# A hybrid Mamba, mixture-of-experts and state-space block: another order of the front, and weights in two loads

### What does this kernel compute?

```python
h = _rmsnorm(x, norm_w)                       # x is the layer norm of the input
xc, z = jnp.split(h @ in_proj_w.T, 2, axis=-1)
xc = _silu(causal_conv(xc, conv_w) + conv_b)  # 4 taps, 256 x 256 weights each
A = -jnp.exp(A_log)
dBC = xc @ x_proj_w.T
delta, Bm, Cm = dBC[..., :64], dBC[..., 64:80], dBC[..., 80:]
delta = _softplus(delta @ dt_proj_w.T + dt_proj_b)
deltaA = jnp.exp(delta[..., None] * A)
BX = (delta * xc)[..., None] * Bm[:, :, None, :]
_, hs = jax.lax.associative_scan(_scan_combine, (deltaA, BX), axis=1)
y = jnp.einsum('blhn,bln->blh', hs, Cm) + D * xc
return x + y * _silu(z) @ out_proj_w.T
```

### Which lines change?

The convolution weights get the layout [partition, k, tap, column] and are loaded by k, with a semaphore each. There are 10 warm-up matmuls in place of 13. The norm signals each tile of 128 tokens, and the transposes go tile by tile. On VectorE the argument of the softplus is made between the second and the third operation of the split of B and C; the pass that stored the unclipped argument is gone, and the step size is made by channel group in one operation that reads PSUM, adds the bias and takes the max. ScalarE's softplus is done by channel group. ScalarE's first Silu stands ahead of the squares of the state-space weights, its copy of the second half's transposes (`take_hT(1)`) behind the softplus, and `take_second_xc` behind the second pair of decays. On TensorE the second half's input projection stands behind Z and two B broadcasts.

```diff
-    WARM_UP = 13
+    WARM_UP = 10
-            sp.dma_start(w_conv[:], w["conv_w"]).then_inc(s_wc, 16)
+            for k in range(KD):
+                sp.dma_start(w_conv[:, k], w["conv_w"][k]).then_inc(s_wc[k], 16)
@@ transposes
-                pe.wait_ge(s_h, h + 1)
-                for k in range(KD):
-                    for t in range(TB):
+                for t in range(TB):
+                    pe.wait_ge(s_h, TB * h + t + 1)
+                    for k in range(KD):
@@ in_proj
                 if use == Z and h == 1:
-                    pe.wait_ge(s_raw, 1)
+                    pe.wait_ge(s_delta, KD)
@@ TensorE's order
             in_proj(0, Z, 0, range(0, 1))
             dt_proj(0)
+            in_proj(0, Z, 0, range(1, KD))
+            pe.wait_ge(s_sel, 1)
+            broadcast_B(0)
+            turn_b(0)
+            in_proj(0, Z, 1)
+            broadcast_B(1)
             in_proj(1, XC, 0)
             in_proj(1, XC, 1)
-            pe.wait_ge(s_sel, 1)
-            broadcast_B(0)
-            broadcast_B(1)
-            turn_b(0)
-            in_proj(0, Z, 0, range(1, KD))
-            in_proj(0, Z, 1)
             broadcast_B(2)
@@ softplus, ScalarE
-                act.wait_ge(s_spin, h + 1)
-                nc.scalar.activation(sp_in[:], sp_in[:], ACT.Exp).then_inc(s_spe, 1)
-                act.wait_ge(s_spe, h + 1)
-                nc.scalar.activation(sp_in[:], sp_in[:], ACT.Ln, bias=1.0).then_inc(s_spl, 1)
+                for m in range(KD):
+                    act.wait_ge(s_spin, KD * h + m + 1)
+                    nc.scalar.activation(sp_in[:, m], sp_in[:, m], ACT.Exp).then_inc(s_spe, 1)
+                for m in range(KD):
+                    act.wait_ge(s_spe, KD * h + m + 1)
+                    nc.scalar.activation(sp_in[:, m], sp_in[:, m], ACT.Ln, bias=1.0).then_inc(s_spl, 1)
@@ ScalarE's order
+            take_conv(0, (0,))
             split.square_ssd(act, 0)
-            take_conv(0)
+            take_conv(0, (1,))
             take_dlow(0)
-            take_hT(1)
             tables.load(tables.EXP)
             nc.scalar.activation(a_exp[:], a_log[:], ACT.Exp).then_inc(s_a, 1)
             softplus(0)
             act.wait_ge(s_a, 1)
             nc.scalar.activation(a_neg[:], a_exp[:], ACT.Copy, scale=-1.0).then_inc(s_a, 1)
-            take_second_xc()
+            take_hT(1)
...
             for n in range(LEAD):
                 decays(0, n)
+                if n == 1:
+                    take_second_xc()
@@ split_bc, VectorE
                 chain.link(nc.vector.tensor_tensor(rest[n:2 * n, :], src, bc3[0:n, h, :], ALU.subtract))
+                if between:
+                    between()
                 chain.link(nc.vector.tensor_copy(bc3[n:2 * n, h, :], rest[n:2 * n, :]))
@@ softplus_in and step_size, VectorE
-                ins.then_inc(s_spin, 1)
-                for m in range(KD):
-                    ins = nc.vector.tensor_scalar(delta[:, h, m, :], bank_of(h, DT)[:, m * TH:(m + 1) * TH],
-                                                  dt_b[:, m:m + 1], None, ALU.add)
-                ins.then_inc(s_raw, 1)
...
-                dve.wait_ge(s_spl, h + 1)
-                dve.wait_ge(s_raw, h + 1)
-                nc.vector.tensor_tensor(delta[:, h], delta[:, h], sp_in[:], ALU.max).then_inc(s_delta, 1)
+                for m in range(KD):
+                    dve.wait_ge(s_spl, KD * h + m + 1)
+                    nc.vector.scalar_tensor_tensor(delta[:, h, m], bank_of(h, DT)[:, m * TH:(m + 1) * TH], dt_b[:, m:m + 1],
+                                                   sp_in[:, m], ALU.add, ALU.max).then_inc(s_delta, 1)
@@ VectorE's order
-            split_bc(0)
-            softplus_in(0)
+            split_bc(0, lambda: softplus_in(0))
```

More of the change, by code:

```diff
@@ L725, in phase_mamba_ffn @@
         w_in = sb("w_in", [P, 2, KD, D])
-        w_conv = sb("w_conv", [P, CT, KD, D])
+        w_conv = sb("w_conv", [P, KD, CT, D])
         w_xp = sb("w_xp", [P, KD, R + 2 * NS])
@@ L776, in phase_mamba_ffn @@
         s_wi = sem("in_proj_loaded")
-        s_wc = sem("conv_loaded")
+        s_wc = [sem(f"conv{k}_loaded") for k in range(KD)]
         s_wd = sem("x_and_dt_proj_loaded")
@@ L798, in phase_mamba_ffn @@
         s_spin = sem("sp_in_ready")
-        s_raw = sem("step_size_argument_taken")
         s_spe = sem("sp_e_ready")
@@ L853, in phase_mamba_ffn @@
         halves = {(0, HT, 1): Bps[:, 0, 0], (0, XC, 1): yps[:, 0], (0, CV, 1): mix_bank[:, 0:TH]}
-        order = [(0, HT, 0), (0, HT, 1), (0, XC, 0), (0, XC, 1), (0, CV, 0), (0, CV, 1), (1, HT), (0, DBC), (0, DT), (1, XC), (0, BT),
-                 (0, Z), (0, UT), (1, CV), (1, Z), (1, DBC), (1, BT), (1, DT), (1, UT)]
+        order = [(0, HT, 0), (0, HT, 1), (0, XC, 0), (0, XC, 1), (0, CV, 0), (0, CV, 1), (1, HT), (0, DBC), (0, DT), (0, BT), (0, Z),
+                 (1, XC), (0, UT), (1, CV), (1, Z), (1, DBC), (1, BT), (1, DT), (1, UT)]
         def bank_of(h, use):
@@ L928, in residual @@
                 pool.wait_ge(s_xn, h + 1)
-                pool.wait_ge(s_h, h + 1)
+                pool.wait_ge(s_h, TB * (h + 1))
                 rows = x_res[:, TB * h:TB * (h + 1), :]
@@ L996, in transposes @@
             def transposes(h):
-                pe.wait_ge(s_h, h + 1)
-                for k in range(KD):
-                    for t in range(TB):
+                for t in range(TB):
+                    pe.wait_ge(s_h, TB * h + t + 1)
+                    for k in range(KD):
                         mm = nc.tensor.transpose(half_of(h, HT, k)[:, t * P:(t + 1) * P], hn[:, t, k * P:(k + 1) * P],
                                                  ident[:])
-                    if h == 0 or k == KD - 1:
-                        mm.then_inc(s_full, 1)
+                        if t == TB - 1 and (h == 0 or k == KD - 1):
+                            mm.then_inc(s_full, 1)
             def in_proj(h, use, m, ks=range(KD)):
                 if use == Z and h == 1:
-                    pe.wait_ge(s_raw, 1)
+                    pe.wait_ge(s_delta, KD)
                 if h == 0:
@@ L1024, in conv @@
                     pe.wait_ge(s_id, 2)
-                    pe.wait_ge(s_wc, 16)
-                mm = nc.tensor.matmul(half_of(h, CV, m), w_conv[:, j, k, m * P:(m + 1) * P],
+                    pe.wait_ge(s_wc[k], 16)
+                mm = nc.tensor.matmul(half_of(h, CV, m), w_conv[:, k, j, m * P:(m + 1) * P],
                                       xc[:, k, h * TH + j:h * TH + j + TH], start=(j == 0 and k == 0),
@@ L1267, in take_second_xc, with take_conv @@
                                      ACT.Copy).then_inc(s_xc[1], 1)
-            def take_conv(h):
-                for k in range(KD):
+            def take_conv(h, ks=range(KD)):
+                for k in ks:
                     act.wait_ge(s_full, full(0, CV, k) if h == 0 else full(1, CV))
@@ L1295, in decays @@
                 if n == 0:
-                    act.wait_ge(s_delta, h + 1)
+                    act.wait_ge(s_delta, KD * (h + 1))
                 wait_if(act, s_scan, step - NDA + 1)
@@ L1411, in normalise @@
                 for t in range(TB):
-                    ins = nc.vector.tensor_scalar(hn[:, t, :], x_res[:, TB * h + t, :], mv[:, t, 0:1],
-                                                  scale_of[:, h, 0, t:t + 1], ALU.subtract, ALU.mult)
-                ins.then_inc(s_h, 1)
+                    nc.vector.tensor_scalar(hn[:, t, :], x_res[:, TB * h + t, :], mv[:, t, 0:1],
+                                                  scale_of[:, h, 0, t:t + 1], ALU.subtract, ALU.mult).then_inc(s_h, 1)
                 dve.wait_ge(s_r2, 2 * h + 2)
@@ L1419, in normalise, with split_bc @@
                 ins.then_inc(s_xn, 1)
-            def split_bc(h):
+            def split_bc(h, between=None):
                 dve.wait_ge(s_full, full(h, DBC))
@@ L1437, in softplus_in, with step_size @@
                 for m in range(KD):
-                    ins = nc.vector.tensor_scalar(sp_in[:, m, :], bank_of(h, DT)[:, m * TH:(m + 1) * TH],
-                                                  dt_b[:, m:m + 1], 30.0, ALU.add, ALU.min)
-                ins.then_inc(s_spin, 1)
+                    nc.vector.tensor_scalar(sp_in[:, m, :], bank_of(h, DT)[:, m * TH:(m + 1) * TH],
+                                            dt_b[:, m:m + 1], 30.0, ALU.add, ALU.min).then_inc(s_spin, 1)
+            def step_size(h):
                 for m in range(KD):
-                    ins = nc.vector.tensor_scalar(delta[:, h, m, :], bank_of(h, DT)[:, m * TH:(m + 1) * TH],
-                                                  dt_b[:, m:m + 1], None, ALU.add)
-                ins.then_inc(s_raw, 1)
-            def step_size(h):
-                dve.wait_ge(s_spl, h + 1)
-                dve.wait_ge(s_raw, h + 1)
-                nc.vector.tensor_tensor(delta[:, h], delta[:, h], sp_in[:], ALU.max).then_inc(s_delta, 1)
-                dve.wait_ge(s_delta, h + 1)
```

(6 more changed lines are left out.)

### What did one profiled run look like?

One profiled execution on the slowest core, in us unless ns is written; L12 is line 12 of the kernel. 1 busy time (PEld: TensorE's weight loads), 2 busy tenths in 40 slices (PEclk: granted clock), 3 DMA queues, 4 the chain that ended last, 5 costly groups with the idle time before them and its releaser, 6 DMA issues. The chain is left out here.

```text
span 215.2 us, 3790 instructions; the slowest of 8 cores (211.4 to 215.2 us)
## 1 busy us (share of the span) xinstructions
PE 193.9 (90%) x1299; PEld 135.4 (63%) x1299; DVE 164.2 (76%) x394; ACT 118.6 (55%) x235; POOL 102.1 (47%) x140
## 2 busy tenths in 40 slices
PE   6899979999959998998989997899898998997981
PEld 6687746766534765443576466649687997864640
DVE  2257899999897798998898877579999296377452
ACT  2276799999999828431234443677722324224340
POOL 7248257869699469446195521230598002012101
PEclk9999999999995899999999999999999999999997
DMA  6895693430302201200000000000121111000000
GB/s 152 210 308 208 206 284 87 163 101 3 97 0 97 97 0 32 70 0 0 0 3 0 0 2 5 0 0 0 13 27 16 21 18 19 3 0 2 0 24 24
DMA packets 14381, 12.32 MB, mean 57 GB/s; under 512 B 10390, under 2 KB 11802, under 8 KB 14234
## 3 DMA queue, kind: packets, MB, share of 16 engines
q1 hardware_dynamic: 14362, 12.08, 20.0%
HBM read 11.25 MB, written 0.29 MB: 54 GB/s over the span
## 5 line engine op out<-in xcount | busy, mean ns | idle before, releaser
L942 POOL TENSOR_TENSOR shared_region<-shared_region,m_c_sb 128x512 f32<-128x512 f32 x31 | 39.2, 1271 | 8.7 <-DVE shared_region L1479 7.9
L1112 PE MATMUL m_yps<-shared_region,ident 128*128 128x512 f32 x64 | 34.0, 618 | 0.4 <-DVE m_g L1489 0.4
L1299 ACT ACTIVATE shared_region<-m_delta,m_a_neg 128x256 f32<-128x256 f32 x64 | 27.4, 496 | 1.2 <-DVE shared_region L1479 1.0
L539 ACT ACTIVATE f_s<-m_front,scale_back 128x512 f32<-128x512 f32 x12 | 8.2, 687 | 18.9 <-PE m_front L490 18.9
L671 DVE SCALAR_TENSOR_TENSOR f_acc<-f_s,f_gate,f_acc 128x256 f32<-128x256 f32 x30 | 14.8, 492 | 2.5 <-ACT f_s L539 1.5
L1479 DVE TENSOR_TENSOR_SCAN shared_region<-shared_region,m_carry,m_Bps 128x256 f32<-128x256 f32 x22 | 15.7, 739 | 0.8
L1112 PEld LDWEIGHTS m_yps<-shared_region,ident 128*128 128x128 f32 x64 | 11.6, 195 | 5.8 <-issue 3.5
L487 PE MATMUL m_front<-f_parts,f_zh 128*128 128x512 f16 x48 | 14.3, 378 | 0.0
L1479 DVE TENSOR_TENSOR_SCAN shared_region<-shared_region,m_Bps 128x256 f32<-128x256 f32 x22 | 13.7, 669 | 0.5
L438 POOL TENSOR_TENSOR f_rr<-f_ss,f_half 128x1 f32<-128x1 f32 x6 | 3.6, 602 | 19.1 <-ACT f_sq L557 19.1
L1969 POOL TENSOR_TENSOR s_rr<-s_ms,shared_region 128x1 f32<-128x1 f32 x2 | 1.1, 538 | 24.2 <-DVE s_ms L2618 24.2
(11 more groups left out here) (432 smaller groups left out, 524.2 us busy)
## 6 DMA issues: line engine op xcount, KB each, us to landing
m_c_sb<-m_c_rows SPq DMA_DIRECT2D x8, 512.0 KB, 3.9
split_whole<-in_L_ffn_expert_w SPq DMA_DIRECT2D x4, 512.0 KB, 8.7
s_w_in<-in_L_attn_b_W_in SPq DMA_DIRECT2D x2, 656.0 KB, 11.7
m_w_conv<-in_L_attn_a_conv_w SPq DMA_DIRECT2D x1, 1024.0 KB, 8.6
x_res<-in_L_attn_a_x SPq DMA_DIRECT2D x2, 256.0 KB, 6.3
m_w_in<-in_L_attn_a_in_proj_w SPq DMA_DIRECT2D x2, 256.0 KB, 8.1
s_w_out<-in_L_attn_b_W_out SPq DMA_DIRECT2D x1, 512.0 KB, 11.5
m_w_out<-in_L_attn_a_out_proj_w SPq DMA_DIRECT2D x1, 256.0 KB, 8.3
```

The source lines that it names most:

```text
L539: nc.scalar.activation(self.s[:, q, EB * j:EB * (j + 1), :].rearrange("p e n -> p (e n)"), self.h_bank(unit), ACT.Silu, scale=self.scale.b ...
L942: nc.gpsimd.tensor_tensor(hc[:, step % NHC], hs[:, step % NHS], bc_mid(c_sb[:, quad % 2, n % NCQ, :], KD), ALU.mult).then_inc(s_hc, 1)
L1112: nc.tensor.matmul(yps[:].rearrange("p k t -> p (k t)"), ident[:], hc[:, step % NHC].rearrange("p k t -> p (k t)"), start=(n == 0), stop=( ...
L1299: ins = nc.scalar.activation(dA[:, step % NDA, m, :], delta[:, h, m, :], ACT.Exp, scale=a_neg[:, m, n:n + 1])
```

### What were the times without the change?

| what | value |
|---|---|
| median of 3 runs | 217.15 us (216.91 to 217.71) |
| the profiled execution, its own time | 216.87 us |
| its span on the slowest core (core 6) | 215.2 us (the cores: 211.4 to 215.2) |
| busy share: PE, DVE, ACT, POOL | 90%, 76%, 55%, 47% |
| mean granted clock of core 6 | 0.977 |
| the convolution weights' load | 1024 KB in one transfer, issued at 2.19 us, landed 8.6 us later |

### What happened to the run time?

Slower: a run takes 1.3% more time than it did.

| kernel | median us | ratio to the kernel before (95% interval) |
|---|---|---|
| before, timed beside the change | 217.43 (216.91 to 217.91) | 1 |
| after | 220.12 (218.37 to 221.59) | 1.0131 (1.0081 to 1.0181) |

A forecast was written before the change was run, and what follows sets the result against it. The prediction took ScalarE and TensorE, both full in the scan loop, as the bound, so their entry counts. Terms -0.9 + 1.0 + 0.25 gave about +0.3 us; forecast 217.4 us, range 215.6 to 219.0.

The forecast's parts named there:

- the convolution and the x projection start earlier: Before the scan: first convolution ends about 1.5 us earlier, x projection and low-rank copy (19.38 us before) only 0.9 us earlier.
- three warm-ups less only let the transposes start sooner: TensorE's front: three fewer warm-up matmuls let the transposes start some 0.7 us sooner.
- the first scan comes at about 25.1 us: Softplus input in the middle of the split and the single max bring the first scan from 26.71 to about 25.1 us.
- the scan's start does not set the end, but the entry of ScalarE and TensorE into the loop: Scan loop: both engines full from 33 to 43 us, nearly until 59; of 1.6 us gained nearly nothing arrives at the end.
- the second softplus in four pieces adds 0.25 us on ScalarE: Second half's softplus on ScalarE: making it in four pieces adds about 0.25 us.
- the entry itself: Low-rank copy's end to copy of B: 9.2 to 10.0 us against 8.6, less 0.9 gained: 0.3 earlier to 0.2 later.
- The sum: Change in total time: -0.9 + 1.0 + 0.25, about +0.3 us.
- The path given for another outcome: About 215.8 us if VectorE's earlier start and shorter passes carry through; faster by over 0.5% had chance 0.29.

### Why the prediction missed

The forecast was no change, 217.4 us in a range of 215.6 to 219.0; measured were 220.12 us, 1.3% slower, outside the range.

**The main cause** is TensorE's granted clock. Two idle times that the change opens on TensorE let it fall from 1.00 to 0.50: 1.26 to 1.85 us ahead of the first broadcast of B, after which it fell in five of eight cores, and up to 1.24 us ahead of the first transposes, after which it fell in two of these five. The second half's input projection, for which ScalarE waits, then takes up to 3.62 us in place of 1.99. Four filler matmuls in the first idle time alone brought the kernel from 1.0131 to 1.0046 of the time before; with the three warm-ups as well it took 1.0011 (0.9985 to 1.0037), with all else of the change in place. The Trainium skill, "TensorE: Matmul & The Clock Gate", Part 1 (The HAM clock gate), has the same two levels, 1.2 and 2.4 GHz, set by how busy the engine has been; the rows at 0.50 and 1.00 agree.

**That the convolution and the x projection start earlier: right, by more than forecast.** Forecast were 0.9 us for ScalarE's copy of the x projection's result (the low-rank copy); in the median core it came at 18.06 in place of 19.27 us, on the slowest core at 17.79 in place of 19.38. The term that was off is ScalarE's pass over the state-space weights: the prediction held its load at 15.43 us, but on the slowest core the pass began at 15.13 without a wait.

**That three warm-ups less only let the transposes start sooner: wrong in two cores of eight.** There the input came late, the engine was idle for 1.15 and 1.24 us, and the first input projection ran at half clock. With 13 warm-ups, in the kernel before and in three variants of the kernel after, none of 32 profiled cores fell there; with 10, in the kernel after and three other variants, five of 32 did. What this fall costs by itself stays within the intervals: 13 warm-ups alone gave 1.0112 (1.0075 to 1.0149) against 1.0131.

**That the first scan comes at about 25.1 us: right.** 24.95 us in the median core, 1.5 us earlier than before.

**That the scan's start does not set the end, but the entry of ScalarE and TensorE into the loop: right in the kernel after, but not the whole of it.** The first scan moved 1.5 us earlier in the median core; ScalarE's copy of the turned B, the mark of its entry, 1.7 us later; the second half's softplus 1.4 us later; and the median span grew by 1.35 us. With TensorE's and ScalarE's orders put back and 13 warm-ups, first scan and entry both came 1.6 us earlier and the time was still 1.0000 (0.9972 to 1.0028): ScalarE then waited 1.34 to 3.22 us for expert weights in six cores of eight. That load is not in the prediction.

**That the second softplus in four pieces adds 0.25 us on ScalarE: less.** From the start of the first piece to the end of the last it took 1.34 us on the slowest core, against 1.28 before.

**The step that failed** is the entry itself. From the end of the low-rank copy to ScalarE's copy of the turned B the prediction counted 9.2 to 10.0 us in the new order, against 8.6 before, and called TensorE "alike". It took the projection at "some 2 us", its price at full clock, and put TensorE's own idle time in front of the broadcast, and what the clock does after it, at nothing without a reason. In core 6 of the kernel after, whose clock held, the stretch took 9.34 us (18.48 to 27.82), inside the count; in core 4, where it fell, 11.34 us (18.17 to 29.51), 2.0 us more. In the five cores that fell it took 10.81 to 12.82 us. With the filler and 13 warm-ups, where no core fell, it took 9.13 to 10.11 us, nearly the count. A smaller part is not the clock: in cores 0 and 1 it held, and the stretch took 10.26 and 10.62 us; there the split of B, with the softplus input in its middle, waited 0.51 and 0.94 us for the step size's projection, which stood behind a late load.

The sum has a slip of its own. Counted at 9.2 to 10.0 against 8.6 us and less the 0.9 gained, the entry comes 0.3 us earlier to 0.5 later, not to 0.2 later. The forecast of 217.4 us does not hang on this slip: its sum took 1.0 us for the entry, the middle of the count less 8.6.

The path given for another outcome was a faster kernel. Slower by over 0.5% had a chance of 0.26, but no path to it was named, and the clock was not among the cases at all.

The metric can make it worse than the median core shows: it takes the slowest of eight cores, and each new idle time is a new chance for one of them to fall. One core of the profiled execution lost 3.14 us more to a late transfer in the state-space layer; the longest wait for it in any other core or kernel of the study was 1.24 us. It is not laid to the change.

### What carries over to other kernels?

When work is moved away from in front of a wait on TensorE, write down the idle time that is left there and price everything behind it at half clock as well: here a broadcast of B went from 0.38 to 0.63 us, and the eight matmuls of the projection from 1.89 to 3.62 us. Where such a gap can't be closed by an order, a few matmuls on the identity in it are cheap: four of them gave back 0.85 points of the 1.3% lost. And ask of any gain in a front who comes early to what: with the old orders put back ScalarE came 1.6 us early to the loop and, in most cores, gave it back in a wait for its expert weights.

### What did the runs show of the hardware?

- With the split of B whole again in the new order, idle times of 0.47 and 0.55 us ahead of the first broadcast were followed by a fall in two cores, while 1.33, 1.47 and 1.64 us were not in three cores of the kernel after. Ahead of the first transposes, 0.92 us was followed by a fall with the old orders and 10 warm-ups, and 1.00 us was not in core 7 of the kernel before. The length of that one gap did not decide it in these traces. The Trainium skill, the same page and part, says that the window in which the activity is looked at runs freely and does not start with the kernel; a lot drawn by each core would look like this, but no run here shows the window.
- At full clock the eight rows of the filler took 0.13 us each, where the warm-ups of the kernel before took 0.22 us each.
- All kernels of the study have a further fall on some cores between about 62 and 75 us, the one before too (cores 0, 2 and 6), behind an idle time of 2.3 to 2.6 us on TensorE ahead of the first injection of the second half. It was not touched here.
